# Attention and 160 experts on one core: five input buffers and two result buffers, and another order of loads and roots

**Profiler page.** The page is one execution under the profiler, slowest core; times in us unless marked ns, Lnnn a source line. Parts: engine busy times, 40 slices in busy tenths (PEclk is TensorE's granted clock), DMA queues, the critical chain, the costliest instruction groups (busy, mean ns, idle before and its releaser), DMA issues.

```text
span 1170.6 us, 32558 instructions
## 1 busy us (share of the span) xinstructions
PE 945.5 (81%) x11601; PEld 559.0 (48%) x11601; DVE 839.4 (72%) x2582; ACT 707.5 (60%) x1540; POOL 574.2 (49%) x621
## 2 busy tenths in 40 slices
PE   6749999999999999999999877799888888786000
PEld 3423444444454444544444365577666666564000
DVE  1889878878898788977886055576778888888323
ACT  3740666666656666566666656688787787776000
POOL 6111000010046750467504787772777777777775
PEclk9975899999999999999999899999899899999555
DMA  4692133343134541245432369798998998988121
GB/s 146 209 323 78 67 114 114 123 141 114 41 110 162 187 146 59 95 160 186 154 93 78 137 167 252 235 315 289 290 310 262 306 293 276 298 287 263 55 61 52
DMA packets 152826, 206.34 MB, mean 176 GB/s; under 512 B 44790, under 2 KB 76252, under 8 KB 152668
## 3 DMA queue, kind: packets, MB, share of 16 engines
q1 hardware_dynamic: 132680, 164.75, 42.3%
q0 software_dynamic: 17792, 37.78, 11.0%
q10 hardware_dynamic: 2196, 1.75, 0.5%
HBM read 89.64 MB, written 114.30 MB: 174 GB/s over the span
## 4 chain that ended last, share of the span: by engine, by line
PE 39%; DVE 24%; POOL 12%; issue 11%; DMA 5%; DVEq 4%; ACT 4%; SPq 1%; ACTq 0%; POOLq 0%
PE ps_o L1452 9%; DVE late L1883 8%; POOL rows L1751 7%; PE ps_s L1435 7%; DVE top L1306 6%; PE ps_top L1417 6%; POOL expert_in L670 4%; DVEq L1877 3%; ACT prob L1249 2%; DMA xg<-expert_in 2%; PE ps_top L1420 2%; PE bank L2083 2%; DVE x_ring L1909 1%; DVEq L1881 1%; PE ps_d L2073 1%
## 5 line engine op out<-in xcount | busy, mean ns | idle before, releaser
L1306 DVE TENSOR_REDUCE top<-ps_top 128x1 f32<-128x512 f32 (+1 forms) x512 | 305.8, 650 | 57.9 <-PE ps_top L1417 41.1
L1249 ACT ACTIVATE prob<-ps_s 128x512 f32<-128x512 f32 (+1 forms) x512 | 261.9, 576 | 134.3 <-PE ps_s L1439 50.0
L670 POOL DMA_INDIRECT expert_in<-x_ring,idx x256 | 251.1, 981 | 129.1 <-issue 75.7
L1751 POOL DMA_INDIRECT rows<-expert_in,idx x256 | 257.2, 1005 | 95.6 <-issue 74.2
L1417 PE MATMUL ps_top<-k,q 56*128 56x512 bf16 (+3 forms) x768 | 231.5, 347 | 23.9 <-DVEq L1387 12.3
L1883 DVE TENSOR_SCALAR late<-w_all 128x192 f32 x954 | 199.0, 277 | 71.5 <-issue 48.0
L1435 PE MATMUL ps_s<-q,k 56*128 56x512 bf16 (+3 forms) x768 | 211.6, 336 | 6.5 <-ACT prob L1249 3.8
L1452 PE MATMUL ps_o<-prob,v_now 128*32 128x512 f32 (+3 forms) x1536 | 168.7, 512 | 4.1 <-ACT prob L1249 3.0
L1187 POOL COPY v_now<-v_all 128x288 f32<-128x288 f32 x14 | 6.0, 429 | 261.3 <-PE ps_o L1452 261.3
L1435 PEld LDWEIGHTS ps_s<-q,k 56*128 56x128 bf16 x768 | 64.2, 94 | 142.0 <-ACT prob L1249 56.9
L2083 PE MATMUL bank<-cst,xg 128*128 128x128 f32 x608 | 102.8, 293 | 29.4 <-DMA xg<-expert_in 26.0
(11 more groups left out here) (228 smaller groups left out, 1461.6 us busy)
## 6 DMA issues: line engine op xcount, KB each, us to landing
expert_in<-zeros SPq DMA_DIRECT2D x16, 2304.0 KB, 10.4
xg<-expert_in SPq DMA_DIRECT2D x144, 256.0 KB
expert_in<-y SPq DMA_DIRECT2D x144, 256.0 KB
q<-q_split SPq DMA_DIRECT2D x32, 224.0 KB
k<-k_split SPq DMA_DIRECT2D x32, 224.0 KB
expert_in<-x_ring,idx POOLq DMA_INDIRECT x256, 2.3
rows<-expert_in,idx POOLq DMA_INDIRECT x256
q_split<-part SPq DMA_DIRECT2D x8, 384.0 KB, 3.9
```

What stands on the lines that cost most here:

```text
L670: pool.indirect_dma_start(m.xs[c // CPB], bass.IndirectOffsetOnAxis(ap=m.idx[:, t, k:k + 1], axis=0), m.x1_ring[:, c % (2 * CPB), t % CT, ...
L1249: act.activation(prob[:, slot + heads[0], 0:n], bank[:, 0:n], ACT.Exp).then_inc(prob_ready, 1)
L1306: nc.vector.reduce_max(top[:, heads[0], cols[0]:cols[0] + 1], scored, AX.X).then_inc(top_taken, 1)
L1751: pool.indirect_dma_start(rows[t % 3][:, k, :], None, m.ys[t // KT], bass.IndirectOffsetOnAxis(ap=m.idx[:, t, k:k + 1], axis=0)).then_inc( ...
```

**Old kernel.**

| what | before |
|---|---|
| time, median of 3 runs | 1175.35 us (1173.55 to 1177.1) |
| the profiled execution's own time, and its span | 1172.39 us, 1170.6 us |
| TensorE, VectorE, ScalarE, GpSimd busy | 81%, 72%, 60%, 49% |
| 830 to 1070 us: mean busy share of the DMA engines | 0.85 to 0.93 in stretches of 40 us |
| first input load of the steps issued | 734.4 us |
| GpSimd's last scatter, first gather, last gather start | 795.4, 814.95, 1159.2 us |
| last result of the steps copied | 1070.3 us |

**Reference program.**

```python
x = layernorm(x + attention(x))                          # normed q and k, causal softmax, output projection
probs = sigmoid(x @ router_w.T + expert_bias)
top_w, top_idx = top_k(probs, 8)
top_w = top_w / (sum(top_w) + 1e-9) * 2.5
h1 = silu(einsum('th,eih->eti', x, w_gate))              # 160 experts, 64 inner features
routed = einsum('eti,ehi->th', h1 * combine, w_down)     # combine: top_w at top_idx, 0 elsewhere
shared = silu(x @ w_gate_shared.T) @ w_down_shared.T
x = layernorm(x + routed + shared)
```

**Patch.** The inputs get five buffers instead of four and the results two instead of three (of 512 columns each); the weights' four load buffers now lie two in `rows` and two in `xg`. SyncE loads the page numbers of batches 0 to 2 earlier and those of batch 3 after the first inputs, each with a semaphore of its own, and issues six weight loads ahead of the two stores of x1. GpSimd takes the first norm's root of chunk 6 ahead of the scatters, and three scatters later that of chunk 7. The second norm's roots are taken for two chunks at once, up to chunk 5. ScalarE loads the table of Silu earlier, and the places of scaling and of the output stores follow.

```diff
-        self.xg, self.y, self.rows = sb("xg", [P, 4 * CH]), sb("y", [P, 3 * CH]), sb("rows", [P, 3 * TOPK * P])
+        self.xg, self.y, self.rows = sb("xg", [P, 5 * CH]), sb("y", [P, 2 * CH]), sb("rows", [P, 3 * TOPK * P])
...
-        parts = [self.rows[:, 0:size], self.rows[:, size:2 * size], self.xg[:, 0:size], self.y[:, 0:size]]
+        parts = [of[:, n * size:(n + 1) * size] for of in (self.rows, self.xg) for n in range(2)]
...
-        te_loaded = sem("te_loaded")
+        te_loaded = [sem(f"te_loaded{b}") for b in range(BATCH)]
...
-        out_at = {n + 24: c for n, c in own_at.items() if c}
+
+        out_at = {}
+        for n, pieces in enumerate(pieces_at):
+            for t_, piece in pieces:
+                if t_ % KT == 3 and t_ > KT and piece == 3:
+                    out_at[n + 2], out_at[n + 3] = t_ // CT - CPB, t_ // CT - 1
...
             for n in range(weights.BUFS, weights.BUFS + 2):
                 weights.load(sp, n)
+            sp.wait_ge(*attended)
+            for b in range(2):
+                load_te(b)
+            for n in range(weights.BUFS + 2, weights.BUFS + 8):
+                weights.load(sp, n)
             for c in C:
                 route.store_x1(sp, c)
-            for n in range(weights.BUFS + 2, W_LOADS):
+
+            load_te(2)
+            for n in range(weights.BUFS + 8, W_LOADS):
                 weights.load(sp, n)
             route.store_te(sp, BATCH - 1)
-            sp.wait_ge(route_done, 1)
-            sp.wait_ge(m.te_moved, 16 * BATCH)
-            for b in range(BATCH):
-                sp.dma_start(te_row[b], m.te[b].rearrange("(o p) a -> o (p a)", o=1)[:, 0:PAGES_B]).then_inc(te_loaded, 16)
 
             sp.wait_ge(w_turned, W_STEPS + 1)
             for n in range(AHEAD):
                 load(n)
+            sp.wait_ge(m.te_moved, 16 * BATCH)
+            load_te(BATCH - 1)
...
-            def take_root2(c):
-                pool.wait_ge(mv2_ready, c + 1)
-                pool.tensor_scalar(var2[c % 2], mv2[c % 2][:, :, 1], EPS, None, ALU.add).then_inc(var2_ready, 1)
-                pool.wait_ge(var2_ready, c + 1)
-                pool.tensor_tensor(rstd2[c % 2], var2[c % 2], m.power[:, :], ALU.pow).then_inc(rstd2_ready, 1)
-
+            def take_roots(first, last):
+
+                n, at = (last - first) * CT, slice(first % (2 * CPB) * CT, first % (2 * CPB) * CT + (last - first) * CT)
+                pool.wait_ge(mv2_ready, last)
+                pool.tensor_scalar(var2[:, 0:n], mv2_all[:, at, 1], EPS, None, ALU.add).then_inc(var2_ready, last - first)
+                pool.wait_ge(var2_ready, last)
+                pool.tensor_tensor(rstd2_all[:, at], var2[:, 0:n], m.power[:, 0:n], ALU.pow).then_inc(rstd2_ready, last - first)
+
+            route.take_root(pool, C[0])
             for n in range(route.scatters, route.scatters + 3):
                 route.scatter(pool, n)
-            route.take_root(pool, C[0])
-            for n in range(route.scatters + 3, route.scatters + 6):
-                route.scatter(pool, n)
             route.take_root(pool, C[1])
-            for n in range(route.scatters + 6, TILES * TOPK):
+            for n in range(route.scatters + 3, TILES * TOPK):
                 route.scatter(pool, n)
...
-                if t % CT == 2 and t > CT:
-                    take_root2(t // CT - 1)
-            take_root2(CHUNKS - 1)
+                if t % KT == 2 and t > KT:
+                    take_roots(t // CT - CPB, t // CT)
+                if t == TILES - 2:
+                    take_roots(CHUNKS - 2, CHUNKS - 1)
+            take_roots(CHUNKS - 1, CHUNKS)
...
+            act.preload_act_table_set("silu_and_others")
             keep_w_to(9, 17)
...
-            act.preload_act_table_set("silu_and_others")
             act.wait_ge(route_done, 1)
...
+            def scale_at(t, piece):
+                if t % KT == 3 and t > KT and piece in (0, 2):
+                    scale(t // CT - CPB + piece // 2)
+                if t == TILES - 1 and piece == 0:
+                    scale(CHUNKS - 2)
```

More of the change, by code:

```diff
@@ L502, in __init__ @@
         self.drop = sb("drop", [P, 1])
-        self.power = sb("power", [P, CT])
+        self.power = sb("power", [P, KT])
         self.stats = sb("stats", [P, CT, 6])
@@ L659, in take_root @@
         pool.wait_ge(m.var1_ready, c + 1)
-        pool.tensor_tensor(m.rstd[:, :], m.var[:, :], m.power[:, :], ALU.pow).then_inc(m.rstd1_ready, 1)
+        pool.tensor_tensor(m.rstd[:, :], m.var[:, :], m.power[:, 0:CT], ALU.pow).then_inc(m.rstd1_ready, 1)
     def scatter(self, pool, n):
@@ L1573, in finish @@
         xg_all, y_all, rows_all = weights.xg, weights.y, weights.rows
-        xg = [xg_all[:, s * CH:(s + 1) * CH].rearrange("p (a e) -> p a e", e=P) for s in range(4)]
-        y = [y_all[:, s * CH:(s + 1) * CH].rearrange("p (a e) -> p a e", e=P) for s in range(3)]
+        xg = [xg_all[:, s * CH:(s + 1) * CH].rearrange("p (a e) -> p a e", e=P) for s in range(5)]
+        y = [y_all[:, s * CH:(s + 1) * CH].rearrange("p (a e) -> p a e", e=P) for s in range(2)]
         rows = [rows_all[:, s * TOPK * P:(s + 1) * TOPK * P].rearrange("p (k e) -> p k e", e=P) for s in range(3)]
@@ L1590, in finish @@
         stats2 = first.take(6)
-        mv2 = [first.take(2 * CT).rearrange("p (a n) -> p a n", n=2) for _ in range(2)]
-        var2 = [first.take(CT) for _ in range(2)]
-        rstd2 = [second.take(CT) for _ in range(2)]
+        mv2_all, var2, rstd2_all = first.take(2 * CPB * CT * 2), first.take(CPB * CT), second.take(2 * CPB * CT)
+        mv2_all = mv2_all.rearrange("p (a n) -> p a n", n=2)
+        mv2, rstd2 = [mv2_all[:, c * CT:(c + 1) * CT, :] for c in range(2 * CPB)], [rstd2_all[:, c * CT:(c + 1) * CT] for c in range(2 * CPB)]
         own = [m.x1_ring[:, s, :, :] for s in range(2 * CPB)]
@@ L1667, in _, with load_te @@
         def _(sp):
+            def load_te(b):
+                sp.dma_start(te_row[b], m.te[b].rearrange("(o p) a -> o (p a)", o=1)[:, 0:PAGES_B]).then_inc(te_loaded[b], 16)
             def load(n):
@@ L1731, in _ @@
                 if n in out_at:
-                    store_out(out_at[n] - 1)
+                    store_out(out_at[n])
             for n in range(NS - 2, NS):
                 store(n)
-            in_loop = sum(n < NS for n in out_at)
-            for c in range(in_loop, C[0] - 2):
-                store_out(c)
             load_own(C[0])
             load_own(C[1])
-            for c in range(C[0] - 2, CHUNKS):
+            for c in range(sum(n < NS for n in out_at), CHUNKS):
                 store_out(c)
@@ L1804, in stage @@
                 if i == 0:
-                    act.wait_ge(te_loaded, 16 * BATCH)
+                    act.wait_ge(te_loaded[b], 16)
                 first = dve_pages[n]
@@ L1875, in stage @@
                 if i == 0:
-                    dve.wait_ge(te_loaded, 16 * BATCH)
+                    dve.wait_ge(te_loaded[b], 16)
                 dve.reg_load(experts_of, te_row[b][0:1, PAGES * i:PAGES * (i + 1)])
@@ L1921, in add_up @@
                 nc.vector.bn_stats(stats2, to).then_inc(stats2_made, 1)
-                if a == 0 and c >= 2:
-                    dve.wait_ge(rstd2_ready, c - 1)
+                if a == 0 and c >= 2 * CPB:
+                    dve.wait_ge(rstd2_ready, c - 2 * CPB + 1)
                 dve.wait_ge(stats2_made, 2 * t + 1)
                 apart(dve, passed)
-                nc.vector.bn_aggr(mv2[c % 2][:, a, :], stats2).then_inc(stats2_made, 1)
+                nc.vector.bn_aggr(mv2[c % (2 * CPB)][:, a, :], stats2).then_inc(stats2_made, 1)
                 if a == CT - 1:
@@ L1934, in scale @@
                     to = own[c % (2 * CPB)][:, a, :]
-                    done = nc.vector.tensor_scalar(to, to, mv2[c % 2][:, a, 0:1], rstd2[c % 2][:, a:a + 1], ALU.subtract, ALU.mult)
+                    done = nc.vector.tensor_scalar(to, to, mv2[c % (2 * CPB)][:, a, 0:1], rstd2[c % (2 * CPB)][:, a:a + 1], ALU.subtract, ALU.mult)
                 done.then_inc(fin_ready, 1)
+            def scale_at(t, piece):
[3 more added lines that the diff above has]
+                    scale(CHUNKS - 2)
             dve.sem_inc(s_freed, 2)
@@ L1969, in _ @@
                 for t, piece in pieces_at[n]:
-                    if t % CT == 3 and piece == 0 and t > CT:
-                        scale(t // CT - 1)
+                    scale_at(t, piece)
                     add_up(t, piece)
@@ L1974, in _ @@
                 for t, piece in pieces_at[n]:
-                    if t % CT == 3 and piece == 0 and t > CT:
-                        scale(t // CT - 1)
+                    scale_at(t, piece)
                     add_up(t, piece)
             for t in range(TILES - KT, TILES):
-                if t % CT == 3:
-                    scale(t // CT - 1)
                 for piece in range(PIECES):
+                    scale_at(t, piece)
                     add_up(t, piece)
```

**Predicted.** GpSimd was taken to set the time from 815 us. Result buffers cost 15 us less 4 of input waits, 11 us; against 3.3 us at the start and part of 3 us of roots: about +5, 1180 us, between 1163 and 1195.

**Effect.** Slower: a run takes 2.0% more time than it did.

| | before | after |
|---|---|---|
| time, median of four runs | 1175.63 us (1173.55 to 1177.1) | 1203.55 us (1196.08 to 1205.32) |
| ratio to before, 95% interval | 1 | 1.0205 [1.0169, 1.0241] |
| span of the profiled execution | 1170.6 us | 1202.4 us |
| ScalarE's first copy of a weight, after attention | 674.4 | 679.9 |
| first input load of the steps | 734.36 | 739.03 |

By the medians the kernel is 28 us slower, by the interval of the ratio 20 to 28 us. The table ahead of the prediction puts the last result of the steps at 1070.3 us: that was the last in a window that ended at 1070. The last copy starts at 1076.7, and that number is used from here on.

A forecast was written before the change was run, and what follows sets the result against it.

The forecast's parts named there:

- +5 us: Whole kernel: net 11 us of cost in the steps against 3.3 us at the start and part of 3 us of roots.
- 15 us of cost: Steps: two result buffers make ScalarE wait for stores, counted as 0.1 us on each of 150 steps.
- some 10 of gains: Less input waiting, 4 us; an earlier start, 3.3 us; and part of 3 us of GpSimd's second roots.
- the change would act through results that are ready later and through the pace of the steps: From 815 us GpSimd sets the time; only the first batch's results, its own work or the steps' pace can move it.
- two result buffers would bind: Steps, ScalarE: copy 0.59, issue about 0.35, landing 4.0 us; 4.9 us a round, 2.5 a step, against 2.0 to 2.27.
- the discount: Steps: stores in long rows may land faster and stalled steps relieve the queue, so only 0.1 us a step was counted.
- a fifth input buffer would give back 4 us: Steps, TensorE: a fifth input buffer takes some of its 22.9 us of waiting for inputs, counted as 4 us.
- the start would come 3.3 us earlier: After attention: chunk 6's root ahead of three scatters brings routing, last weight turning and first input load about 3.3 us earlier.
- joint roots would spare GpSimd some 3 us: GpSimd's second norm: three of eight roots go, about 1.4 us each, less a longer root over eight columns.

**Why the prediction was right in direction and wrong in size.**

The main cause of the 28 us is that the third result buffer is gone. The same kernel with a third result buffer added and everything else kept takes 1176.85 us instead of 1203.55, which is the time of the kernel before (ratio 0.9997 [0.997, 1.0024]); dividing the memory anew in the kernel before, with no other edit, takes 1194.24 us. From the first input load to the last result copy, the three kernels with two result buffers (the whole change, the new division alone, and the whole change with one input buffer fewer) take 368 to 372 us, the three with three result buffers 342 to 349.

The prediction had +5 us, as what was left of 15 us of cost after some 10 of gains, and gave slower by over 0.3% a chance of 0.44 against 0.38 for faster: the direction came out as forecast, but the forecast hardly chose between the two. Of the 23 us that it missed, 14 lie in the cost and most of the rest in gains that did not show in the time.

- **That the change would act through results that are ready later and through the pace of the steps, and so on GpSimd's gathers: right.** The first gather came 88.4 us after the first input load instead of 80.6, and the gathers took 363.7 us from the first to the last instead of 344.2.
- **That two result buffers would bind: right.** The prediction had a buffer come round in a copy, an issue and a landing, about 4.9 us, or 2.5 us a step. A round took 4.75 us by the stores that were waited for. ScalarE's waits for stores went from 0.2 to 81.4 us, and a step took 2.45 us on the average instead of 2.25.
- **The cost of that, put at 15 us: this is the step that failed.** The bare cycle was close; the discount on it was not. Taken whole, 2.47 us against steps of 2.25 would have been an estimate of 33 us on 152 steps. The prediction counted 0.1 us a step, expecting that stores in long rows land faster than the 4.0 us of the one kind of store that the profile had timed, and that stalled steps relieve the queue. The stores on the chain of waits that set the end landed in a median of 4.13 us. The steps lengthened by 0.19 us each, 29.3 us over 152: from 1.98 to 2.19 us in the first batch, from 2.28 to 2.46 behind it. The Trainium skill's page "DMA: Bandwidth & Descriptors", section "Anatomy of one DMA — SWDGE (gpsimd) path", fits a transfer on GpSimd's path as about 2.0 us and its bytes over 436 GB/s, an estimate of 2.6 us for 256 KB. The stores here are issued from SyncE, beside other traffic that keeps the DMA engines 84% to 86% busy between 740 and 1070 us, and took 1.5 us longer than that estimate: the measured number decides here.
- **That a fifth input buffer would give back 4 us: no.** It took far more of the waiting and none of the time. In the changed kernel TensorE's wait for inputs fell from 22.9 to 1.7 us, but it waited for the stalled ScalarE instead. With three result buffers the fifth input buffer brings TensorE's wait for inputs from 29.9 to 2.4 us, and the kernels with five and with four inputs take 1176.85 and 1177.19 us. GpSimd sets the pace there: after its first wait it issues gathers without a long pause in both, 346 us from the first to the last, and the wait for inputs turns into one for VectorE's staged weights (34.7 us instead of 16.7).
- **That the start would come 3.3 us earlier: 0.8 us in the trace, which is not clear of its spread.** The root of chunk 6 did come 3.2 us earlier after attention. By the last exponential of chunk 7 1.8 us were left, and behind it ScalarE now loads the table of Silu, 1.28 us, between that exponential and the weights that it must keep. There the load lies on the chain that set the end. In the kernel before the load stood at the end, where ScalarE had to wait 1.12 us more for TensorE anyway. The Trainium skill's page "ScalarE: Activation LUTs", section "What ACT_TABLE_LOAD costs", has 1283 ns for the load itself, and the trace agrees. With a drain that page of the Trainium skill has about 2.66 us for a switch to another set; there the measurement decides, as in this trace the load starts 0.01 us behind the exponential and the next weight copy 0.02 us behind the load. That the load ate its part of the gain is read from the traces, and was not tried by moving it back. And the stretch from the end of attention to the first input load took 59.2 us in the changed kernel and 63.6 in the same kernel with four input buffers used, though the two have the same instructions up to there: one trace can't tell 0.8 us from 3.3 or from nothing.
- **That joint roots would spare GpSimd some 3 us: the work yes, the time no.** The power by which GpSimd takes a root takes 1.77 us over eight columns, over four 1.05. With the new order alone, on four input and three result buffers, roots and their additions took 8.8 us instead of 11.5, but the 256 gathers took 261.3 us instead of 257.2, and that kernel takes the same time as before (ratio 1.0011 [0.998, 1.0041]).

**What to carry to other kernels.**

Judge the number of buffers on each side by the round of one buffer, fill, issue and landing under load, over the time between fills, and take the landing from the traffic of that stretch without a discount: here the stores that were waited for needed 4.1 us; at 2.25 us a step two buffers leave a store 2 x 2.25 - 0.59 = 3.9 us, three 6.2 us. A long wait for inputs (29.9 us here) doesn't show that another input buffer pays where another engine, here GpSimd with its gathers, sets the pace. And a one-time load that is moved earlier is only hidden if its engine idles in the new place; here, by the traces alone, the table load of 1.28 us moved from a place with 1.12 us of waiting behind it to one between dependent work.

**What the runs showed of the hardware that was not expected.**

Two 256 KB streams in steady turns, a load and a store a step, gave the stores on the chain a landing of 4.1 to 4.35 us whether four or five input buffers were in use (medians 4.09 with four, 4.13 and 4.35 with five). GpSimd's power takes 0.72 us more for four more columns even on a tile this small: over 128x8 it took 1.77 us on the mean of three, over 128x4 1.05 us, so that a root for two chunks at once saves 0.33 us of power, beside the addition that goes with it. And the same attention code ended between 669.6 and 679.9 us in six traces, a spread as large as many of the effects that one would like to read from a single trace.
